# Key bias moved from TensorE to VectorE, keys summed on GpSimd, key tiles ahead of the output projection

**Profiler page.** One profiled execution on the slowest core, in us unless ns is written; L12 is line 12 of the kernel. 1 busy time (PEld: TensorE's weight loads), 2 busy tenths in 40 slices (PEclk: granted clock), 3 DMA queues, 4 the chain that ended last, 5 costly groups with the idle time before them and its releaser, 6 DMA issues.

```text
span 605.5 us, 12215 instructions
## 1 busy us (share of the span) xinstructions
PE 591.7 (98%) x3898; PEld 527.6 (87%) x3898; DVE 520.8 (86%) x1340; ACT 385.5 (64%) x660; POOL 401.4 (66%) x569
## 2 busy tenths in 40 slices
PE   9999999999999999999999999999999999999995
PEld 7886898989989898998989999898998989897785
DVE  4887889878988889878998789987898888888997
ACT  6747758574776847577684775757477584714661
POOL 1478249195783948669395775939578394898483
PEclk9999999999999999999999999999999999999999
DMA  8402010002002030100203011030200102000002
GB/s 317 141 23 69 2 36 36 35 2 88 18 11 93 0 104 0 69 35 0 104 0 104 0 56 48 0 104 0 94 10 16 56 1 71 0 36 2 35 1 106
DMA packets 8673, 29.09 MB, mean 48 GB/s; under 512 B 1090, under 2 KB 1732, under 8 KB 8388
## 3 DMA queue, kind: packets, MB, share of 16 engines
q1 hardware_dynamic: 8352, 28.45, 13.3%
q10 hardware_dynamic: 292, 0.28, 0.1%
HBM read 20.33 MB, written 8.39 MB: 47 GB/s over the span
## 4 chain that ended last, share of the span: by engine, by line
PE 83%; DVE 7%; POOL 4%; ACT 3%; issue 2%; DMA 1%; SPq 0%; POOLq 0%; DVEq 0%
PE F L637 17%; PE M L658 17%; PE M L572 12%; PE T L534 11%; PE T L613 7%; PE F L558 6%; PE state L587 4%; PE T L601 4%; PE T L545 2%; POOL g L402 1%; POOL g L399 1%; DVE g_lo L1195 1%; PE M L576 1%; DVE st L1114 1%; DMA attn<-in_wkv 1%
## 5 line engine op out<-in xcount | busy, mean ns | idle before, releaser
L912 ACT ACTIVATE g<-F,b_all,step 128x512 f32<-128x512 f32 x128 | 99.6, 778 | 51.4 <-PE F L637 51.0
L1195 DVE SCALAR_TENSOR_TENSOR g_lo<-g,vec,g_hi 128x512 fp32r<-128x512 f32 x128 | 113.5, 889 | 19.6 <-ACT g_hi L917 18.9
L658 PE MATMUL M<-w_t,g_hi 128*128 128x256 f32 x496 | 124.8, 289 | 1.2 <-DVE g_lo L1195 0.6
L658 PE MATMUL M<-w_t,g_lo 128*128 128x256 f32 x496 | 121.5, 281 | 0.0
L637 PE MATMUL F<-at_hi,w_t 128*128 128x512 f32 x240 | 100.2, 418 | 0.5 <-ACT g L912 0.5
L658 PEld LDWEIGHTS M<-w_t,g_hi 128*128 128x128 f32 x496 | 93.2, 188 | 3.4 <-DVE g_lo L1195 1.0
L637 PE MATMUL F<-at_lo,w_t 128*128 128x512 f32 x240 | 95.0, 396 | 0.0
L658 PEld LDWEIGHTS M<-w_t,g_lo 128*128 128x128 f32 x496 | 93.6, 189 | 1.2
L917 ACT ACTIVATE g_hi<-g,vec 128x512 fp32r<-128x512 f32 x128 | 89.8, 714 | 0.0
L1114 DVE BATCH_NORM_STATS2 st<-T 128x6 f32<-128x512 f32 x128 | 87.0, 686 | 1.1 <-PE T L534 1.1
L453 POOL TENSOR_TENSOR r<-var,minus_half 128x4 f32<-128x4 f32 x16 | 16.8, 1047 | 103.9 <-DVE var L1148 103.9
(11 more groups left out here) (192 smaller groups left out, 1476.9 us busy)
## 6 DMA issues: line engine op xcount, KB each, us to landing
x_bo<-in_x SPq DMA_DIRECT2D x16, 512.0 KB, 3.3
xt_raw<-in_x_turned SPq DMA_DIRECT2D x15, 512.0 KB, 3.7
out<-y SPq DMA_DIRECT2D x15, 512.0 KB, 2.9
g<-in_w SPq DMA_DIRECT2D x2, 1024.0 KB, 9.2
xt_raw<-in_x_turned SPq DMA_DIRECT2D x2, 256.0 KB, 3.7
attn<-in_wkv SPq DMA_DIRECT2D x1, 512.0 KB, 5.3
y<-in_wq ACTq DMA_DIRECT2D x1, 256.0 KB, 3.7
y<-in_wo SPq DMA_DIRECT2D x1, 256.0 KB, 10.8
```

Source lines behind the costliest of these rows:

```text
L658: mm = pe.matmul(rows[:, 0:E], part[:, h.par, j, t * P:t * P + P], w2_t[:, j], start=(j == 0 and part is g_hi), stop=(j == HC - 1 and part ...
L912: act.activation(g[:, j], F[bank][:], ACT.Gelu, scale=step[:, 0:1], bias=b1_all[:, j:j + 1]).then_inc(gelu_made, 1)
L1195: dve.scalar_tensor_tensor(g_lo[:, h.par, j], g[:, j], vcol("g2", j), f32(g_hi[:, h.par, j]), ALU.mult, ALU.subtract).then_inc(g_lo_made, 1)
```

**Old kernel.**

| | before |
|---|---|
| median time | 607.3 us |
| profiled execution: time, span | 607.25 us, 605.5 us |
| TensorE matmul busy | 591.7 us (98%) |
| VectorE busy | 520.8 us (86%) |
| ScalarE busy | 385.5 us (64%) |
| GpSimd busy | 401.4 us (66%) |
| chain that ended last | TensorE 83%, VectorE 7%, GpSimd 4%, ScalarE 3% |
| GpSimd sum of a 128x256 tile (x_bo, L390) | 1122 ns mean |
| GpSimd idle ahead of its power for the first norm (L453) | 103.9 us in all, released by VectorE |

**Task.**

```python
# x: (8, 1024, 256), 16 heads of 16
q = elu(x @ Wq.T + bq) + 1
k = elu(x @ Wk.T + bk) + 1
v = x @ Wv.T + bv
KV = einsum('bhsd,bhsm->bhmd', k, v)
Z = 1 / (einsum('bhsd,bhd->bhs', q, k.sum(axis=2)) + 1e-6)
a = einsum('bhsd,bhmd,bhs->bshm', q, KV, Z).reshape(bsz, seq, 256) @ Wo.T + bo
x = layernorm(x + a)
h = layer_norm(x, ln1_g, ln1_b)
h = gelu(h @ ternary(w1).T + b1)            # 1024 wide
h = layer_norm(h, ln2_g, ln2_b) @ ternary(w2).T + b2
out = layernorm(x + h)
```

**Modification.** For the halves whose keys are projected in halves 2 to 13 (halves 4 to 15), the bias matmul goes. VectorE writes k + bias from the bank into k_sb (key_rows) with a row bk_all loaded once; ScalarE makes relu(-k) and relu(k) of it and exp of the first; GpSimd adds the two. TensorE now does the key tiles 1, 2 and 3 ahead of the output projection and the second q tile behind it, and feed_2 of half n - 2 moves behind the output projection. The second q tile's exponentials move from z to attn. In odd halves the masking of kv on VectorE moves behind the first y2 tile. Halves 0 and 1 keep the old way.

```diff
...
         x_bo = sb("x_bo", [P, 2, NT, E])
         y1 = sb("y1", [P, NT, E])
         z = sb("z", [P, NT, E])
-        exp_q = z[:].rearrange("p t e -> p (t e)").rearrange("p (c s) -> p c s", c=EC)
+        def exp_q(h, c):
+            rows = z[:, 0:2] if c == 0 else z[:, 2:4] if h.n < 4 else attn[:, 0:2]
+            return rows.rearrange("p t e -> p (t e)")
         ht_hi, ht_lo = at_hi, at_lo
         g = sb("g", [P, HC, TOK])
         g_hi = sb("g_hi", [P, 2, HC, TOK], F32R)
...
                     rows = pool.tensor_tensor(x_bo[:, h.par, t], x_bo[:, h.par, t], bo_all[:], ALU.add)
                 rows.then_inc(x_bo_made, 1)
+            def make_k(h, t):
+                pool.wait_ge(exp_k_made, h.at(NT, t + 1))
+                pool.tensor_tensor(k_sb[:, t], exp_k[:, t % 2], k_sb[:, t], ALU.add).then_inc(k_made, 1)
+            pool.memset(pool_unused[:], 0.0).then_inc(k_made, 2 * NT)
             pool.wait_ge(rows_loaded, 48)
             rows_plus_bo(Half(0))
...
                                        ALU.add).then_inc(x1_e_made, 1)
             def half(h):
+                if 2 <= h.n < NH - 2:
+                    for t in range(3):
+                        make_k(h.ahead(2), t)
                 power1(h)
+                if 2 <= h.n < NH - 2:
+                    make_k(h.ahead(2), 3)
                 pool.wait_ge(r1_made, h.at(4, 4))
                 if h.n >= 1:
                     power2(h.ahead(-1))
...
                         k += 1
                 mm.then_inc(f_filled, 1)
-            def project_kv(t, mu, xt_hi=xt_hi, xt_lo=xt_lo, first=False):
+            def project_kv(t, mu, xt_hi=xt_hi, xt_lo=xt_lo, first=False, bias=False):
                 u, bank = mu.take()
                 after(pe, m_drained, u - 1)
...
                     if first and w is wkv_lo:
                         pe.wait_ge(w_lo_made, 2)
                     for ec in range(EC):
-                        pe.matmul(M[bank][:], xt[:, ec, t * P:t * P + P], w[:, ec], start=(k == 0), stop=False)
+                        mm = pe.matmul(M[bank][:], xt[:, ec, t * P:t * P + P], w[:, ec], start=(k == 0),
+                                       stop=(not bias and k == 3 * EC - 1))
                         k += 1
                 if first:
                     pe.wait_ge(prep, PREP_BK)
-                pe.matmul(M[bank][:, 0:E], ones_r[:], bk_parts[:], start=False, stop=True).then_inc(m_filled, 1)
-
-            def sum_state(h, kv_drained, tiles=range(NT)):
+                if bias:
+                    mm = pe.matmul(M[bank][:, 0:E], ones_r[:], bk_parts[:], start=False, stop=True)
+                mm.then_inc(m_filled, 1)
+            def sum_state(h, keys_made, count, tiles=range(NT)):
                 if h.par == 0 and h.n >= 2 and 0 in tiles:
                     pe.wait_ge(kv_made, (h.n // 2) * 2 * EC + 2 * EC * h.lap)
-                pe.wait_ge(m_drained, kv_drained)
+                pe.wait_ge(keys_made, count)
                 for t in tiles:
                     for c in range(EC):
                         first = h.par == 0 and t == 0
...
                 if near:
                     pe.wait_ge(xt_made, h.at(1, 3))
                     project_q(h.ahead(2), 0, fu)
-                    project_kv(0, mu)
+                    project_kv(0, mu, bias=(h.n < 2))
                 attend(h, 0, tu)
                 attend(h, 1, tu)
-                if h.n == 0:
-                    project_kv(1, mu)
-                if h.n >= 2:
-                    feed_2(h.ahead(-2), NT - 1, mu)
+                if near and h.n != 1:
+                    project_kv(1, mu, bias=(h.n < 2))
                 attend(h, 2, tu)
                 attend(h, 3, tu)
                 attn_drained = tu.first + tu.k
-                if near and h.n >= 1:
-                    project_kv(1, mu)
-                if near:
-                    first_keys_drained = mu.first + mu.k
+                if h.n == 1:
+                    project_kv(1, mu, bias=True)
+                if near and h.n >= 2:
+                    project_kv(2, mu)
+                first_keys_drained = mu.first + mu.k
                 if h.n == 0:
                     w1_times_c1(tu)
                 pe.wait_ge(t_drained, attn_drained)
                 for c in range(EC):
                     turn(tu, [(t, attn[:, t, c * P:c * P + P]) for t in range(NT)])
                 a_turned = tu.first + tu.k
-                if near:
+                if h.n < 2:
                     project_q(h.ahead(2), 1, fu)
+                elif near:
+                    project_kv(3, mu)
                 if late:
                     turn_gelu(h.ahead(-1), 1, 0, tu)
                 pe.wait_ge(t_drained, a_turned)
                 if h.n == 0:
                     pe.wait_ge(w_lo_made, 3)
                 project_o(tu)
+                if h.n >= 2:
+                    feed_2(h.ahead(-2), NT - 1, mu)
                 if late:
                     for t in range(1, NT):
                         turn_gelu(h.ahead(-1), 1, t, tu)
-                if near:
+                if h.n < 2:
                     for t in range(2, NT):
-                        project_kv(t, mu)
+                        project_kv(t, mu, bias=True)
                     kv_drained = mu.first + mu.k
+                elif near:
+                    project_q(h.ahead(2), 1, fu)
                 if h.n == 0:
                     rows_u, rows_bank = tu.ahead(EC)
                     pe.wait_ge(t_drained, rows_u - 2)
                     pe.wait_ge(prep, PREP_TERN2)
                     w2_times_rows(rows_bank, range(0, HC // 2))
-                if near:
-                    sum_state(h.ahead(2), first_keys_drained, range(0, 2))
+                if h.n < 2:
+                    sum_state(h.ahead(2), m_drained, first_keys_drained, range(0, 2))
+                elif near:
+                    sum_state(h.ahead(2), k_made, h.at(NT, 2), range(0, 2))
                 h_turned = turn_z(h, tu)
                 if late:
                     feed_2(h.ahead(-1), 0, mu)
                 if h.n == 0:
                     tu.take()
                     w2_times_rows(rows_bank, range(HC // 2, HC)).then_inc(t_filled, 1)
-                if near:
-                    sum_state(h.ahead(2), kv_drained, range(2, NT))
+                if h.n < 2:
+                    sum_state(h.ahead(2), m_drained, kv_drained, range(2, NT))
+                elif near:
+                    sum_state(h.ahead(2), k_made, h.at(NT, NT), range(2, NT))
                 pe.wait_ge(t_drained, h_turned)
                 for j in range(HC):
                     feed_1(h, j, fu)
...
                 u, bank = fu.take()
                 act.wait_ge(f_filled, u + 1)
                 after(act, q_made, h.ahead(-1).at(EC, c + 1))
-                act.activation(exp_q[:, c], F[bank][:], ACT.Relu, scale=-1.0,
+                act.activation(exp_q(h, c), F[bank][:], ACT.Relu, scale=-1.0,
                                bias=minus_bq[:, c:c + 1]).then_inc(relu_q_made, 1)
                 act.wait_ge(relu_q_made, h.at(EC, c + 1))
-                act.activation(exp_q[:, c], exp_q[:, c], ACT.Exp, scale=-1.0).then_inc(exp_q_made, 1)
-
-            def keys_values(h, t, mu):
+                act.activation(exp_q(h, c), exp_q(h, c), ACT.Exp, scale=-1.0).then_inc(exp_q_made, 1)
+            def take_values(h, t, mu):
                 u, bank = mu.take()
                 act.wait_ge(m_filled, u + 1)
                 act.activation(v_sb[:, t, :, 0:P], M[bank][:, E:2 * E].rearrange("p (c m) -> p c m", c=EC),
-                               ACT.Identity)
+                               ACT.Identity).then_inc(v_taken, 1)
+                return u
+            def exp_keys(h, t, u):
+                act.wait_ge(m_drained, u + 1)
+                act.wait_ge(k_made, h.ahead(-2).at(NT, t - 1))
+                act.activation(exp_k[:, t % 2], k_sb[:, t], ACT.Relu, scale=-1.0).then_inc(relu_k_made, 1)
+                act.wait_ge(relu_k_made, h.at(NT, t + 1))
+                act.activation(k_sb[:, t], k_sb[:, t], ACT.Relu)
+                act.activation(exp_k[:, t % 2], exp_k[:, t % 2], ACT.Exp, scale=-1.0).then_inc(exp_k_made, 1)
+            def keys_values(h, t, mu):
+                u = take_values(h, t, mu)
                 after(act, m_drained, u - 1)
-                act.activation(exp_k[:, t % 2], M[bank][:, 0:E], ACT.Relu, scale=-1.0,
+                act.activation(exp_k[:, t % 2], M[u % 2][:, 0:E], ACT.Relu, scale=-1.0,
                                bias=ones[:, 0:1]).then_inc(relu_k_made, 1)
                 act.wait_ge(relu_k_made, h.at(NT, t + 1))
                 act.activation(exp_k[:, t % 2], exp_k[:, t % 2], ACT.Exp, scale=-1.0).then_inc(exp_k_made, 1)
...
                     tu.take()
                 if near:
                     exps_q(h.ahead(2), 0, fu)
-                    keys_values(h.ahead(2), 0, mu)
-                if h.n >= 2:
-                    mu.take()
+                    if h.n < 2:
```

(88 more changed lines are left out.)

**Predicted.** TensorE was taken to set the time where the change acts. Removed matmuls' 5.8 us less 3 us of waits and stalls gave about 3 us, from 607.3 to 604.3 us; predicted 604.2 us, range 601.4 to 608.0.

**After the run.** The kernel needs nearly the same time, 0.35% more.

The changed kernel takes 609.4 us (median of 6 runs, 609.14 to 609.68) where the kernel before took 607.0 us on the same chip: a ratio of 1.0035, 95% interval 1.0025 to 1.0045. It is slower, by a small amount that is clear of the noise; the prediction was 604.2 us and faster, with 601.4 to 608.0 us as its range.

The account below looks back on a forecast made before the run.

Parts of the forecast that it names:

- The removed matmuls: TensorE, 48 key tiles in halves 2 to 13: each bias matmul removed saves 0.12 us, about 5.8 us in all.
- new short waits at the turn of attn and the output projection: TensorE waits for VectorE at these two places: 0.1 to 0.2 us per half, 1.2 to 2.4 us in all.
- the forecast's highest price: Upper end for the waits at the turn of attn and output projection: 0.2 us per half, 2.4 us in all.
- the stall of odd halves: Later second q tile pushes VectorE's second g_lo back: some 0.3 us after five or six odd halves, 1.5 to 2 us.
- The prediction's own losses: Waits at attn's turn and the output projection, 1.2 to 2.4 us, plus odd halves' stall, 1.5 to 2 us.
- The way to the slower side: VectorE 1 us behind in most halves; TensorE waits 0.7 us, 12 times, at third key tile and output projection: 610 us; slower 0.15.

**Why the prediction was wrong.**

**The main cause: VectorE's order in odd halves.** The change took the kernel from 607.0 to 609.4 us, where 604.2 us was predicted. From half 3 to half 10 it makes even halves 0.44 us shorter and odd halves 0.76 us longer. In odd halves TensorE's last gelu turn waits for VectorE to drain the first gelu tile. VectorE is late there for two reasons: the masking of kv, which the change put behind the first y2 tile, and the second q tile, which it put late, ahead of the statistics of the last gelu tile. Putting both right removes the whole wait and gives 601.9 us. Of the two the mask costs more: put back alone, it gives 604.6 us.

| kernel | median us | half 5, us | half 6, us | halves 1 to 12, us | first gelu statistics of half 5, us after the first feed_1 product |
|---|---|---|---|---|---|
| before | 607.3 | 35.93 | 35.93 | 430.4 | 11.65 |
| changed | 609.4 | 36.69 | 35.49 | 432.6 | 12.93 |
| changed, kv masked ahead of the y2 tile again | 604.6 | 35.98 | 35.49 | 428.4 | 12.25 |
| changed, last gelu statistics ahead of the second q tile | 605.9 | 36.11 | 35.49 | 429.7 | 12.39 |
| changed, both | 601.9 | 35.49 | 35.48 | 425.8 | 11.66 |
| changed, GpSimd sums one column | 608.8 | 36.67 | 35.48 | 432.5 | 12.94 |
| before, mask moved alone | 611.4 | 36.56 | 35.93 | 434.3 | 12.37 |
| changed, both, bias matmuls back | 605.1 | 35.74 | 35.75 | 428.6 | 11.63 |

The excess of the odd half over the even one follows the last column: 1.20 us at 12.93, 0.62 at 12.39, 0.49 at 12.25, nothing at 11.66. The halves are read from one trace of each kernel; the time ahead of half 1 differs by up to 1.0 us between these traces without a cause in the edits, so the column of halves 1 to 12 is the firmer comparison. (The kernel before took 607.0 us beside the changed one, 607.2 us beside the four variants below it in the table, and 607.35 us beside the last two.)

**The removed matmuls: right in sign, too large.** The prediction took 0.12 us each, 5.8 us in all, less 1.2 to 2.4 us of new short waits at the turn of attn and the output projection. With both orders right, putting the 48 matmuls back costs 3.1 us, so 2.7 us of the 5.8 are given back. The two places were named rightly (0.08 us and 0.09 us of each half are lost there), and the price was a little low. With the forecast's highest price the matmuls would have brought 3.4 us.

**The step that failed: the stall of odd halves.** The prediction saw that VectorE had only 0.23 us to spare ahead of the second g_lo, and that the later second q tile pushes it back. It put the stall at 0.3 us after five or six odd halves, 1.5 to 2 us in all, and spoke only of the q tile. The loss measured 36.69 - 35.49 = 1.20 us in such a half, four times that: the last gelu turn starts 0.96 us later behind feed_1 than before, and the next product 0.22 us later behind the turn. With the mask put back, the late q tile still costs 0.49 us a half and 2.8 us in all (604.6 against 601.9 us), part of it not at the gelu turn: TensorE starts the feed_2 tile that reuses the first y2 tile's bank 0.25 us later, right behind VectorE's drain of that bank. The moved mask was not priced at all. Moved alone into the kernel before, it cost 4.1 us, and half 1, where nothing else of the change acts on this stretch, lost 0.67 us. Putting it back into the changed kernel brought 4.8 us (4.2 us of it in halves 1 to 12) and made it faster than the kernel before, by 2.5 us.

**The sum.** The prediction's own losses, 1.2 to 2.4 and 1.5 to 2 us, add up to 2.7 to 4.4 us. It took off 3 us, near the low end; the middle, about 3.6 us, would have given 605.1 us. That the kernel with the mask put back takes 604.6 us, near the forecast 604.2 us, is luck: the matmuls bring 3.1 us and not 5.8, the q tile costs 2.8 us and not 1.5 to 2, and a gain of 2.2 us that was not forecast makes up for both.

**Why a mask moved behind a short instruction costs this much.** Its work did not grow: 1.97 us from its start to the next instruction before, 1.70 us after. Before, it stood between the rows of kv and the y2 tile and so filled the time in which x_e, the y2 tile's input from GpSimd, was not ready. Moved, it leaves VectorE idle for 0.64 us and then stands ahead of the first two g_lo. In the changed kernel it makes the first of them start 0.35 us later, and the two then take 2.46 us instead of 2.11 us, another 0.35 us. The gelu statistics behind them, which free the bank of TensorE's last gelu turn, are late by both. The move brings only the y2 tile forward, and in the odd halves of the kernel before no wait of TensorE was for it.

**The way to the slower side was wrongly placed.** The prediction's slow case had VectorE a full 1 us behind, with TensorE waiting at the third key tile and at the output projection, for 610 us. VectorE was indeed 1.28 us later in odd halves, but TensorE met it at an earlier place, at the last gelu turn of the odd half, ahead of all key tiles of the next half, since the T bank of that turn frees with the first gelu statistics. The lag does not carry over: from half 4 to half 10, even halves take 35.49 to 35.51 us. So 610 us would have been near the measured 609.4 us by another way.

**A gain that was not forecast.** The rest of the change, without the removed matmuls and with both orders right, is worth 0.18 us a half: 35.74 us instead of 35.93 us, and 605.1 instead of 607.3 us. Three gelu turns behind the output projection took 1.36 us from their start to the next product before (256.10 to 257.46 us). With a feed_2 tile between the projection and them they take 1.23 us. That the delay before was the wait for VectorE's drain of the output projection (256.30 to 256.99 us) fits the times and was not tested by itself.

**GpSimd.** It got the longest share of the chain that ended last, 46%, after 4% before. Cutting its key sums to one column left halves 1 to 12 at 432.5 us (432.6 us) and the odd half at 36.67 us, while its share of the chain fell to 5%. Moving the mask alone in the kernel before, with no key sum on GpSimd, gave it 43%. So the share did not tell what GpSimd cost. The idle time ahead of y2 does end with GpSimd's x_e; what an earlier x_e would bring was not tried.

**What to carry to other kernels.**

On an engine that runs in order, an instruction moved behind one that waits is not just moved: the idle time that it filled is lost, and what stands behind it starts later. Before moving work, write down for each instruction ahead of it how long its operands are still missing, and follow the engine's unbroken stretch to the first place where the bottleneck engine waits for a bank or a tile; the spare time there (here about a quarter of a microsecond) is all that a reorder may use. When a kernel alternates between two kinds of stages, compare their lengths one by one: here one kind got 0.44 us shorter and the other 0.76 us longer, which the sum hides. A large share of one engine in the chain that ended last is a reason to test that engine, not a result.

**What the runs showed of the hardware.**

A small VectorE instruction can take as long as the GpSimd instruction beside it. In the odd half of the kernel after, the mask's 128x8 instruction and GpSimd's sum of a 128x256 tile read:

```profile
235.44 0.70 DVE L1155 TENSOR_SCALAR kv<-head_mask,k_sum 128x8 f32<-128x8 f32 x1
```

```profile
235.32 0.79 POOL L445 TENSOR_TENSOR x_e<-x_e,mean_rows 128x256 f32<-128x256 f32 x1
```

VectorE's starts 0.12 us after GpSimd's and ends at 236.14 us, 0.03 us after GpSimd's at 236.11 us. In the kernel before, the same instruction took 0.22 us where it started (232.58 us) while GpSimd was between two instructions (232.51 to 232.65 us). The Trainium skill, in "SBUF — State Buffer", section "Who interferes with whom", says that a VectorE instruction in a mode that uses two ports and a GpSimd instruction exclude each other for the whole of an instruction. The times agree for this instruction; that it ran in such a mode is not shown by a run.

The g_lo instruction, with two inputs in SBUF, took 0.73 us at 244.14 us, beside GpSimd's power of four columns, and 1.22 us at 242.00 us, beside its sums of x_bo. The same section says that a VectorE instruction with two SBUF inputs contends with a GpSimd instruction that reads SBUF. The trace agrees in part: every g_lo recorded by itself in the kernel after that took over 1 us overlapped such a 128x256 sum, but others beside a sum took no more than 0.75 us. VectorE's own times change when its work shifts against GpSimd's: the first two g_lo take 2.46 us with the mask moved and 2.11 us with it put back. That contention with GpSimd is the reason for this pair was not tested.
